# Two-layer gated kernel: denominators and inverses in PSUM, numerators and sigmoid weights on GpSimd, x first in the accumulators, new orders

## The diff under test

- The scans of the denominators (backward, "e") of units 2 to 7 write to PSUM instead of SBUF, and the sum with the bonus, the Ln and the Exp go on there in place (`work`). TensorE makes the denominators of units 0 and 1 alone and no numerator; it made both of units 0 to 3.
- GpSimd adds all numerators and multiplies them with the sigmoid (`weigh`), except unit 4's, so the ratio of a unit is its condition. The gain of layer 1 is moved into the inverse's Exp and its cap.
- x is added into the accumulators by four matmuls through the identity, ahead of the dense products. The sigmoid of layer 1 reads PSUM; ScalarE copies x1 out in two pieces. The clamp of x moves from VectorE to GpSimd, the squares from GpSimd to ScalarE.
- The far exponents of unit 0 are made by VectorE, not TensorE. The first transfer brings the small constants with k's first tile; the rest of k comes in two.
- `keep_warm` matmuls have up to 512 columns instead of 256; the one norm product replaces two; the residual's transposes move from behind the first hidden products into the last; the lists of all engines have new orders.

```diff
-PE_UNITS = (0, 1, 2, 3)
-SB_UNITS = tuple(s for s in range(UNITS) if s not in PE_UNITS)
-
-
-def build(nc, k_d, x_d, ga_d, w0_d, lb_d, wa_d, wb_d, out_d):
+Y_BANKS = (0, 1, 2, 3, 4, 5)
...
 
-        warm = sb("warm", [P, 256])
...
-        def den_ps(s):
-            return ps[:, s % 2, 0:NEAR]
-
-        def num_ps(s):
-            return ps[:, 2 + s % 2, 0:NEAR]
+        def work(s):
+            return ps[:, (0, 1, 2, 3, 0, 4, 5, 4)[s], 0:NEAR]
+
+        def far_ex(s):
+            return ps[:, s % CT, NEAR:NEAR + FAR] if s <= CT else ex[:, s, :]
 
         def h_ps(e):
...
 
         @block.sync
         def _(sp):
-            sp.dma_start(k_all[:, HEAD:HEAD + T], k_d[:, HEAD:HEAD + T]).then_inc(k_in[0], 16)
-            sp.dma_start(k_all[:, HEAD + T:], k_d[:, HEAD + T:]).then_inc(k_in[1], 16)
+            sp.dma_start(k_all[:, 0:HEAD + T], hk_d).then_inc(k_in[0], 16)
+            sp.dma_start(k_sb[:, 1, :], k1_d).then_inc(k_in[1], 16)
+            sp.dma_start(k_sb[:, 2:, :], k23_d).then_inc(k_in[2], 16)
             sp.dma_start(x_sb[:], x_d).then_inc(x_in, 16)
...
                 V.tensor_scalar(kc[:, 0, :], k_sb[:, 0, :], CLAMP, None, ALU.min).then_inc(kc0_done, 1)
+
+            def far_exponents():
+                dve.wait_ge(steps_done, 1)
+                dve.wait_ge(lnd_done, 1)
+                dve.wait_ge(kc0_done, 1)
+                V.scalar_tensor_tensor(far_ex(0), steps[:], lnd[:, 0:1], kc[:, 0, NEAR:], ALU.mult, ALU.add
+                                       ).then_inc(ex0_done, 1)
 
             def forward(s, a):
...
-                V.tensor_tensor_scan(back, col(dec, s).broadcast_to([P, NEAR]), back, far[:, s, a:a + 1],
-                                     ALU.mult, ALU.add).then_inc(bwd_done, 1)
+                dve.wait_ge(far_e_done[s // CT], s % CT + 1)
+                V.scalar_tensor_tensor(far_ex(s), far_ex(s), 1.0, k_sb[:, s % CT, NEAR:], ALU.mult, ALU.mult,
+                                       accum_out=far[:, s, 1:2]).then_inc(far_v_done[s // CT], 1)
+
+            def backward_e(s):
+                dve.wait_ge(scaled_done[s // CT], s % CT + 1)
+                dve.wait_ge(far_e_done[s // CT], s % CT + 1)
+                if s == CT:
+                    dve.wait_ge(cond0_made, 1)
+                if s == CT + 1 or s == CT + 2:
+                    dve.wait_ge(sig1_done, 2 * (s - CT))
+                    dve.wait_ge(x1_done, s - CT)
+                if s == CT + 3:
+                    dve.wait_ge(cond1_done, 2)
+                back = f[:, s, 0, :] if s in PE_DENS else work(s)
+                V.tensor_tensor_scan(back[:, ::-1], col(dec, s).broadcast_to([P, NEAR]), f[:, s, 0, :][:, ::-1],
+                                     far[:, s, 0:1], ALU.mult, ALU.add).then_inc(bwd_e_done[s // CT], 1)
+
+            def backward_v(s):
+                dve.wait_ge(scaled_done[s // CT], s % CT + 1)
+                dve.wait_ge(far_v_done[s // CT], s % CT + 1)
+                back = f[:, s, 1, :][:, ::-1]
+                V.tensor_tensor_scan(back, col(dec, s).broadcast_to([P, NEAR]), back, far[:, s, 1:2],
+                                     ALU.mult, ALU.add).then_inc(bwd_v_done[s // CT], 1)
 
             def denominator(s):
-                dve.wait_ge(eu_done, s + 1)
-                dve.wait_ge(bwd_done, 2 * s + 1)
-                V.tensor_tensor(f[:, s, 0, :], f[:, s, 0, :], eu[:, s, :], ALU.add).then_inc(den_done, 1)
-
-            def ratio(s):
-                dve.wait_ge(inv_done, s + 1)
-                if s in PE_UNITS:
-                    dve.wait_ge(num0_done, PE_UNITS.index(s) + 1)
-                else:
-                    dve.wait_ge(num_done, SB_UNITS.index(s) + 1)
-                num = num_ps(s) if s in PE_UNITS else f[:, s, 1, :]
-                V.scalar_tensor_tensor(f[:, s, 1, :], f[:, s, 0, :], 1.0 / DEN_MIN, num, ALU.min, ALU.mult
+                dve.wait_ge(eu_done[s // CT], s % CT + 1)
+                dve.wait_ge(bwd_e_done[s // CT], s % CT + 1)
+                V.tensor_tensor(work(s), work(s), eu[:, s, :], ALU.add).then_inc(den_done[s // CT], 1)
+
+            def condition(s):
+                dve.wait_ge(inv_done[s // CT], s % CT + 1)
+                dve.wait_ge(num_weighed[s // CT], s % CT + (1 if s < CT else 0))
+                l, ct = divmod(s, CT)
+                V.scalar_tensor_tensor((cond1 if l else cond0)[:, ct, :], work(s), cap if l else 1.0 / DEN_MIN,
+                                       f[:, s, 1, :], ALU.min, ALU.mult).then_inc(cond1_done if l else cond0_made, 1)
+
+            def ratio_first():
+                dve.wait_ge(inv_done[1], 1)
+                dve.wait_ge(num_done[1], 1)
+                V.scalar_tensor_tensor(f[:, CT, 1, :], work(CT), cap, f[:, CT, 1, :], ALU.min, ALU.mult
                                        ).then_inc(ratio_done, 1)
 
-            def cut_x():
-                dve.wait_ge(x_in, 16)
-                V.tensor_scalar(sig0[:], x_sb[:], X_MIN, None, ALU.max).then_inc(xc_done, 1)
-
-            def condition0_last():
-                ct = CT - 1
-                dve.wait_ge(sig0_step, 3)
-                dve.wait_ge(ratio_done, ct + 1)
-                V.tensor_tensor(cond0[:, ct, :], f[:, ct, 1, :], sig0[:, ct, :], ALU.mult).then_inc(cond0_last, 1)
+            def condition1_first():
+                dve.wait_ge(sig1_done, 1)
+                dve.wait_ge(ratio_done, 1)
+                V.tensor_tensor(cond1[:, 0, :], sig1_first, f[:, CT, 1, :], ALU.mult).then_inc(cond1_done, 1)
 
             def top2_front(l):
...
                 V.tensor_tensor(cw[:, 1], cw[:, 1], rec[:, 1].unsqueeze(2).broadcast_to([P, TT, NE]), ALU.mult
                                 ).then_inc(cw_done, 1)
-
-            def end_ffn0(o):
-                dve.wait_ge(ffn0_done, o // 2 + 1)
-                V.tensor_tensor(x1[:, o, :], acc(o), x_sb[:, o, :], ALU.add).then_inc(x1_done, 1)
-
-            def condition1(ct):
-                dve.wait_ge(sig1_done, ct + 1)
...
             ln_decays()
+            scales()
+            far_exponents()
             forward(0, 0)
+            forward(4, 0)
             forward(0, 1)
-            scales()
             forward(1, 0)
             far_values(0)
-            cut_x()
-            backward(0, 0)
             forward(1, 1)
+            backward_e(0)
+            forward(2, 0)
+            backward_e(1)
+            backward_v(0)
             far_values(1)
-            forward(2, 0)
-            backward(0, 1)
+            forward(2, 1)
+            backward_v(1)
+            forward(3, 0)
+            forward(3, 1)
+            forward(4, 1)
+            backward_e(2)
             far_values(2)
-            forward(2, 1)
-            backward(1, 0)
-            backward(1, 1)
-            ratio(0)
-            forward(3, 0)
-            backward(2, 0)
-            backward(2, 1)
-            forward(3, 1)
-            forward(4, 0)
-            ratio(1)
+            condition(0)
             far_values(3)
-            forward(4, 1)
-            backward(3, 0)
-            ratio(2)
-            backward(3, 1)
+            backward_v(2)
+            denominator(2)
+            condition(1)
+            backward_e(3)
+            backward_v(3)
+            denominator(3)
+            condition(2)
             forward(5, 0)
-            backward(4, 0)
+            far_values(4)
+            condition(3)
             forward(5, 1)
-            ratio(3)
-            condition0_last()
+            backward_e(4)
+            top2_front(0)
+            denominator(4)
+            top2_back(0)
+            weigh_lora()
+            backward_v(4)
+            far_values(5)
             forward(6, 0)
-            denominator(4)
-            top2_front(0)
+            backward_v(5)
+            ratio_first()
+            condition1_first()
+            backward_e(5)
             forward(6, 1)
-            top2_back(0)
-            far_values(4)
-            weigh_lora()
-            backward(4, 1)
-            far_values(5)
-            backward(5, 0)
-            ratio(4)
             denominator(5)
-            end_ffn0(0)
-            end_ffn0(1)
...
             A = nc.scalar.activation
 
             def setup():
-                nc.scalar.dma_start(k_all[:, 0:HEAD], k_d[:, 0:HEAD]).then_inc(head_in, 16)
                 nc.scalar.preload_act_table_set("natural_log_exp_and_others")
-                act.wait_ge(head_in, 16)
...
                 A(tl[:, s % 2, :], steps[:], ACT.Copy, scale=col(lnd, s)).then_inc(tl_done, 1)
 
             def far_sum(s):
-                if s < CT:
-                    act.wait_ge(grown, s + 1)
+                if s == 0:
+                    act.wait_ge(ex0_done, 1)
+                elif s < CT:
+                    act.wait_ge(grown, s)
                 else:
                     act.wait_ge(ex_done, s - CT + 1)
-                A(ex[:, s, :], grow_ps(s) if s < CT else ex[:, s, :], ACT.Exp, accum_out=far[:, s, 0:1]).then_inc(far_e_done, 1)
```

(243 more changed lines are left out.)

230 lines of the change are left out of this document (93 added, 137 removed).

## What the kernel has to compute

```python
def cond(r, k, w, u, emb):                       # bidirectional WKV
    tf = sigmoid(sum(emb))
    decay = exp(-exp(w)) * (0.5 + 0.5 * tf)
    ek = exp(min(k, 30)); ekv = ek * k
    nf, df = forward_scan(ekv, decay), forward_scan(ek, decay)
    nb, db = backward_scan(ekv, decay), backward_scan(ek, decay)
    euk = exp(min(u + k, 30))
    num = nf + nb - ekv + euk * k
    den = df + db - ek + euk
    return sigmoid(r) * num / max(den, 1e-8) * (0.8 + 0.2 * tf)

def ffn0(x):      # 512x512 dense, gate of 8 experts, top 2, LoRA of rank 16
    return x @ W.T + sum_e 16 * weight[e] * (x @ A[e].T) @ B[e].T
def ffn1(x):      # router on x / norm(x), top 2 of 8, experts of rank 128
    return sum_e weight[e] * (x @ Wa[e] @ Wb[e])

x = x + ffn0(cond(x, k, w0, u0, emb))
x = x + ffn1(cond(x, k, w1, u1, emb))
```

## The kernel as it stood

| | |
|---|---|
| time, median of 3 runs | 72.9 us (72.33 to 73.56) |
| profiled execution: time / span of its slowest core | 72.26 / 70.3 us |
| PE busy | 62.7 us, 89% |
| DVE busy | 51.4 us, 73% |
| ACT busy | 36.2 us, 51% |
| POOL busy | 30.1 us, 43% |
| chain that ended last | PE 70%, DVE 15%, DMA 6%, issue 4%, ACT 1% |

### Its profile

How to read it: one execution, slowest core, us unless ns; L and a number is a source line. 1 busy time by engine, 2 the same in 40 slices (tenths; PEclk the granted TensorE clock), 3 DMA queues, 4 the chain that set the end, 5 groups by cost and what they waited for, 6 DMA issues and landing times.

```text
span 70.3 us, 923 instructions; the slowest of 8 cores (68.7 to 70.3 us)
## 1 busy us (share of the span) xinstructions
PE 62.7 (89%) x259; PEld 46.4 (66%) x259; DVE 51.4 (73%) x128; ACT 36.2 (51%) x87; POOL 30.1 (43%) x51
## 2 busy tenths in 40 slices
PE   2959969988999999997599999999999999999920
PEld 2728737857879989875388888787985444444500
DVE  2036606999999998999999997945400599988860
ACT  3426256999969992677699364066068400000000
POOL 6947486898895836424006939474000000000000
PEclk9999999999999999999999999999999999999999
DMA  0898899899999981000000000000000000000025
GB/s 0 189 211 186 292 354 343 260 337 340 312 326 364 326 317 65 0 0 0 0 0 5 0 0 0 0 0 0 9 0 0 0 0 0 0 0 0 0 112 187
DMA packets 2021, 7.97 MB, mean 113 GB/s; under 512 B 352, under 2 KB 608, under 8 KB 1376
## 3 DMA queue, kind: packets, MB, share of 16 engines
q1 hardware_dynamic: 1872, 7.90, 35.9%
q10 hardware_dynamic: 144, 0.02, 0.2%
HBM read 7.39 MB, written 0.52 MB: 113 GB/s over the span
## 4 chain that ended last, share of the span: by engine, by line
PE 70%; DVE 15%; DMA 6%; issue 4%; ACT 1%; DVEq 1%
PE ps L849 20%; PE ps L871 18%; DMA k_all<-k_dram 6%; PE ps L741 5%; PE ps L798 5%; DVE f L267 4%; PE ps L826 3%; PE ps L772 3%; PE ps L784 3%; DVE f L252 2%; DVE ex L257 2%; PE ps L769 2%; PE ps L767 2%; PE ps L763 2%; PE ps L755 2%
## 5 line engine op out<-in xcount | busy, mean ns | idle before, releaser
L849 PE MATMUL ps<-cond,wa 128*128 128x256 f32 x64 | 14.8, 384 | 0.0
L871 PE MATMUL ps<-wb,ht 128*128 128x512 f32 x30 | 13.0, 592 | 0.0
L849 PEld LDWEIGHTS ps<-cond,wa 128*128 128x128 f32 x64 | 11.9, 190 | 1.4
L252 DVE TENSOR_TENSOR_SCAN f<-ps,ek 128x256 f32<-128x256 f32 x16 | 10.6, 670 | 2.1 <-ACT ek L463 2.1
L267 DVE TENSOR_TENSOR_SCAN f<-ps,far,f 128x256 f32<-128x256 f32 x16 | 11.4, 729 | 0.1
L358 DVE SCALAR_TENSOR_TENSOR y_sb<-ps,cw,y_sb 128x512 f32<-128x512 f32 x15 | 10.6, 747 | 0.7
L871 PEld LDWEIGHTS ps<-wb,ht 128*128 128x128 f32 x30 | 5.7, 190 | 6.7 <-issue 5.3
L741 PE MATMUL ps<-warm 128*128 128x256 f32 x20 | 8.1, 573 | 1.3 <-DVE warm L211 1.3
L662 POOL TENSOR_TENSOR euv<-eu,k_all 128x256 f32<-128x256 f32 x8 | 6.2, 774 | 3.0 <-ACT eu L467 3.0
L798 PE MATMUL ps<-cond,w 128*128 128x256 f32 x32 | 7.4, 379 | 0.0
L741 PEld LDWEIGHTS ps<-warm 128*128 128x128 f32 x20 | 5.6, 290 | 2.3 <-DVE warm L211 1.3
(11 more groups left out here) (115 smaller groups left out, 103.1 us busy)
## 6 DMA issues: line engine op xcount, KB each, us to landing
wa<-wa_dram SPq DMA_DIRECT2D x2, 1024.0 KB, 15.6
wb<-wb_dram SPq DMA_DIRECT2D x2, 1024.0 KB, 20.4
w<-w_dram SPq DMA_DIRECT2D x1, 1024.0 KB, 11.6
k_all<-k_dram SPq DMA_DIRECT2D x1, 768.0 KB, 7.2
x_sb<-x_dram SPq DMA_DIRECT2D x1, 512.0 KB, 8.4
ga<-ga_dram SPq DMA_DIRECT2D x1, 272.0 KB, 8.9
lb<-lb_dram SPq DMA_DIRECT2D x1, 272.0 KB, 11.8
k_all<-k_dram SPq DMA_DIRECT2D x1, 256.0 KB, 3.8
```

Source lines behind the costliest of these rows:

```text
L252: V.tensor_tensor_scan(f[:, s, a, :], col(dec, s).broadcast_to([P, NEAR]), ek[:, ct, a, :], 0.0, ALU.mult, ALU.add).then_inc(fwd_done, 1)
L849: mm = MM(h_ps(e), wa[:, k, e * P:(e + 1) * P], cond1[:, k, :], start=k == 0 and e % 2 == 0, stop=k == CT - 1, skip_group_check=True)
L871: MM(ps[:, bank, :], lhs, wb[:, e, :], start=True, stop=True).then_inc(y_done, 1)
```

## Measured

Change in run time: -3.8%.

The changed kernel takes 70.0 us (median of 4 runs, 69.45 to 71.53) against 72.9 us; the ratio is 0.962, 95% interval 0.953 to 0.971. The ratio is taken over the fast executions alone, those within 1.5% of the fastest of their kernel. The slowest core's span in the profiled execution is 67.6 us against 70.3 us.

The account below looks back on a forecast made before the run. It took TensorE, VectorE and ScalarE as nearly full up to the gate, then a latency chain, then TensorE to the end. Gains 2.8 + 0.4 - 0.3 = 2.9 us gave 70.0 us, range 68.2 to 71.9.

Parts of the forecast that it names:

- layer 0's logits 1.8 us earlier: First stretch, up to the gate's last product: lighter VectorE list brings logits to 26.3 us, some 1.8 us earlier.
- the addition of x: Latency chain between logits and layer 1's first condition: the addition leaves it, about 0.45 us.
- less work ahead of the LoRA weights: Same latency chain: less VectorE and ScalarE work stands ahead of the LoRA weights, about 0.7 us more.
- router to outputs: Behind layer 1's first condition: one norm product goes, 0.4 us, less 0.3 us of waiting; outputs stay.
- a dropped norm product: Behind layer 1's first condition: one norm product goes, 0.4 us gained.
- waiting for the second condition: Layer 1's hidden products may wait some tenths for the second condition, counted as 0.3 us lost.
- TensorE's relief: First stretch: twelve of sixteen sum matmuls go, four for x come, net 3.4 us, more than can be collected.
- the lighter list of VectorE: First stretch: VectorE loses clamp, four additions and four multiplications, gains two denominators and one exponent; logits 1.8 us earlier.
- The late start: At the start: wider warm matmuls delay the embedding's sum; decays up to 1.5 us later, much absorbed by VectorE's idle time.
- The rival, a clock lost in a pause: Before the first dense product: late start, idle TensorE loses its clock, dense and gate products double; about 74.5 us; slower 0.05.

## Looking back

### Why the time came out as forecast, and where the forecast was off

**The total was right, its parts were not all.** The forecast was 70.0 us and 2.9 us of gain: layer 0's logits 1.8 us earlier, about 1.1 us out of the chain from there to layer 1's first condition (0.45 us for the addition of x, 0.7 us for less work ahead of the LoRA weights), and 0.1 us net behind it. The first two make 2.95 us, of which it counted 2.8 us. The measured time is 70.0 us, ratio 0.962 (0.953 to 0.971). From the slowest core of the one kernel to that of the other, the logits came 0.7 us earlier where 1.8 us were forecast, the chain behind them was 1.1 us shorter as forecast, and what follows 0.9 us shorter where 0.1 us was forecast. That the total met the forecast is luck: two terms were off in opposite ways.

**The main cause: the two stretches behind the logits got shorter, by 2.0 us on every core.** From the logits to layer 1's first router product it took 7.01 us before and 5.93 us after; from there to the first output product 18.04 us and 17.13 us. The spans' medians over the cores fell by the same 2.0 us, from 69.05 to 67.05 us. The largest single piece is the addition of x. With it back on VectorE, and on cores that kept their clock, the first stretch took 6.62 us, 0.69 us more, and the second 17.34 us, 0.21 us more: 0.9 us of the 2.0 us. So the first stretch was forecast rightly in sum (1.1 us), but its halves were not: 0.45 us was forecast for the addition, and it is the larger one. The other 0.4 us of the first stretch is read from the traces: less work of VectorE between the top-2 pieces.

**The step that was undersized: router to outputs.** The forecast gave 0.4 us for a dropped norm product, minus 0.3 us of waiting for the second condition. The traces give 0.66 us for the norm products (0.56 + 0.44 us before, 0.34 us after) and 0.31 us for three router products (1.49 us to 1.18 us), less 0.06 us for the residual's transposes: 0.91 us. TensorE did not wait for the later conditions, so the 0.3 us of waiting had no counterpart. It has one when VectorE adds x: then TensorE's second router product waits for the second condition and the stretch is 0.2 us longer. So that wait was kept away by another part of the same change. The dropped norm product was not tried by itself.

**The step that failed: the logits 1.8 us earlier.** The forecast took TensorE's relief (net 8 of the 256-column matmuls, 3.4 us) as more than enough and the lighter list of VectorE as what remained. In the middle core the logits were done at 26.76 us before and 26.84 us after. This compares one traced execution of each kernel. The other executions allow a little more: the middle core's span was 69.55 us in the median of 21 further executions of the kernel before and 67.0 to 67.25 us in the four of the changed kernel, 2.5 us where the two stretches behind the logits give 2.0 us. So the logits came at most about 0.5 us earlier, where 1.8 us were forecast. Four runs show parts of the reason:

- TensorE's relief alone bought little: the kernel before without 8 of its sum matmuls had the logits 0.3 us earlier on the cores with full clock. VectorE's list, which in the kernel before has hardly a pause from 11.6 to 28 us, stood right behind it.
- It was needed all the same: with 12 such matmuls put into the changed kernel (5.2 us, adding zeros, four more than the change took away net), the logits came 3.6 us later after the sum of the embedding, and the time was 72.6 us, that of the kernel before (ratio 1.000, 0.989 to 1.011). An estimate for eight, from 1.7 us less of TensorE and up to 0.5 us that the other engines lose again, is 70.9 to 71.4 us.
- The late start ate part: three warm matmuls of 512 columns took TensorE until 6.0 to 6.8 us, and the sum of the embedding waited behind them, where it had started at 4.0 to 4.9 us. The forecast saw this, put it at up to 1.5 us, and held that VectorE's idle time absorbed much of it. It was 2.2 us in the middle core. With those matmuls at 256 columns again the first dense product started 0.85 us earlier. So 0.85 us of the 2.2 us came through.
- GpSimd's list, over which the changed kernel's chain runs ahead of the logits, is not the bound alone either. Taking away its four multiplications of layer 0 brought only 0.3 us at the logits, since ScalarE's inverse was ready no sooner, and another 0.3 us between logits and router. That the rest of the missing gain lies in the full lists of VectorE, ScalarE and GpSimd together fits this, but is not shown. Of the 1.9 us that were missing in the traced executions, some 0.75 us (1.9 less 0.85 and 0.3) stay unassigned, and more if part of the late start is taken as forecast.

**What made up for it in the total: the slowest core.** The time is that of the slowest of eight cores. In the traced execution of the kernel before that core had a late first transfer (clamp of k at 4.65 us, the others at 3.54 to 4.06 us), and its span was 1.0 us over the next. In the changed kernel the sum of the embedding waits for the warm matmuls anyway, so a late landing is hidden: the core with the earliest clamp of all, at 3.47 us, had its sum as late as any, at 6.80 us, and with layer 0's weighing left out a core with its clamp at 4.83 us had a span of 66.7 us against 66.45 us in the median. The logits of the slowest core came 0.7 us earlier (28.21 to 27.49 us), and the forecast, worked out on one core's rows, took that for an effect of the lists. The other executions bear out one half of this. In 21 further ones of the kernel before the slowest core was 1.7 us over the middle core in the median, and 1.0 us or more in 18. In the changed kernel it was 0.6 us over in the two executions of 69.45 us, but 1.6 and 2.8 us over in those of 70.56 and 71.53 us. So a core that stands apart is the rule in the kernel before and has not gone from the changed one; what made it in the executions without a trace is open.

**The rival, a clock lost in a pause, did not come, and was near.** It supposed that the late start delays everything, and that TensorE falls idle before the first dense product and loses its clock. The pause came, 1.29 us in the slowest core, and the granted clock stayed at 1.00. With the addition of x back on VectorE and the four matmuls with x gone the pause was 2.9 to 3.1 us, six cores ran their first dense products at 0.50 (1.2 GHz), their logits came about 2 us later and the kernel took 73.2 us. With four matmuls of no use in their place no core fell to 0.50, and the addition still cost its 0.9 us. So the matmuls with x did two things: they took 0.9 us out of the chain, and they filled the pause. The Trainium skill, page "TensorE: Matmul & The Clock Gate", section "Part 1: The HAM clock gate (the "warmup" mystery)", says that the idle array's default is the half clock and that activity releases it. By that rule the traces agree: 0.50 of the clock after the long pause on six cores, 1.00 after the short one on all. Two cores kept 1.00 through the long pause as well.

### What to carry to other kernels

Taking work off the busiest engine shows only as far as the next engine's list allows; compare the places of one event (here the logits) over all cores, not on the slowest alone, before you credit a stretch with a gain. What stands in a pure latency chain, such as an addition between two engines' pieces, can be worth more than its own length (0.9 us here, for a first addition of 0.43 us), and can be given to an accumulating engine that pauses. Leave a pause of TensorE filled: the same matmuls that seemed free work kept its clock. And when matmuls are put back to test what their absence was worth, put back as many as went net.

### What the runs showed of the hardware

- A granted clock of 0.81 came in some versions of this kernel and not in others. It showed as 0.81 in three traces: on all eight cores from about 24 us with narrow first warm matmuls, on two cores from about 23 us in the kernel before with fewer sums, and on four cores from about 25 us with idle matmuls for those with x. In executions without a trace a mean clock of 0.84 to 0.88 over the span points to it. By the two together it came in all 4 executions with narrow first warm matmuls, in all 5 of the kernel before with fewer sums, in all 4 with idle matmuls for those with x, in 3 of 11 with x added on VectorE, and in 1 of 2 without layer 0's weighing. It came in none of the 21 executions of the kernel before in turn with them on the same two chips, in none of 5 with the ballast of zeros, and in none of 4 of the changed kernel. It costs more than any reordering here: router to first output took 20.57 us instead of 17.13 us. What in a version calls it was not found.
- The Trainium skill, page "TensorE: Matmul & The Clock Gate", section "Seeing it yourself", names a peak-current limiter that takes a whole die to 13/16 (81.2%) of the clock once three of its cores run dense matmuls, and would budget 1.95 GHz for sustained dense matmul on all cores. The level agrees with the 0.81 measured. The whole die does not: two of a die's four cores stood at 0.81 from about 23 or 25 us on, while the other two stayed at 1.00. Nor does the budget fit here: the changed kernel's eight cores ran nearly gapless matmuls from 33 to 64 us at 1.00, so the measurement decides.
- The same pause had different ends on different cores: with 2.9 to 3.1 us of it, six cores fell to 0.50 and two, with 2.9 us, kept 1.00.
